# A vision tower's image pairs: router products taken before the norm's scaling, more digits beside the strips, merged retention updates, 64-row transposes

### What is the reference?

```python
y = relu(batch_norm(einsum('oc,bchw->bohw', conv1_w, x)))
wdyn = einsum('ok,bkhw->bohw', conv2_w, y) + conv2_b
h = einsum('bckhw,bkhw->bchw', unfold(x), wdyn).reshape(b, h * w, c)
h = concatenate([cls_tok, h], axis=1)
...
n = layernorm(h)
Q, K, V = xpos_rope(n @ W_Q), xpos_rope(n @ W_K, downscale=True), n @ W_V
h = h + einsum('bnm,bmv->bnv', einsum('bnd,bmd->bnm', Q, K) * D, V)   # D: gamma ** (n - m), causal
...
n = layernorm(h)
weights = n @ wr + br
sel = top_k(weights, S // 2)[:-1]
ffn = gelu(n[sel] @ w1 + b1) @ w2 + b2
h = h + n + scatter(ffn * weights[sel])
```

### Which lines change?

Router products come from the tokens less their mean, in the tile `base`; the division by the standard deviation is applied to the sums when the keys are made. They are formed ahead of the normalisation on GpSimd, and GpSimd waits until the keys are made before it goes on. Eight requests are made beside the strips, of 14, and five or six beside FFN steps; the next pair's norm stands between the last ones. In the last pair, products begin in the retention and the first four token transposes are issued in its closing slots. Retention updates the state once a slot for both chunks; the rotation is one VectorE instruction of 1024 elements for three of 512, 256 and 256. The patch transposes of a strip are eight of 64 rows instead of four of 128, into one pair of PSUM banks instead of alternating ones.

```diff
-    put("cmask", 128, (i[:, None] <= i[None, :]) * GAMMA ** -128.0)
+    causal = (i[:, None] <= i[None, :]) * 1.0
+    put("cmask", 128, np.stack([causal * GAMMA ** -256.0, causal], axis=1))
...
-        SUM_STRIPS = (1, 2, 4, 7)
-        FIRST_ASKING = NG - 5
-        TWICE, LATE = 9, 4
-        LATE_FILLS = {1: 4, 2: 5, 5: 6, 6: 7}
-        NEARLY = 5
+        PRODUCTS = (1, 2, 0, 3)
+        SUM_STRIPS = {0: 1, 1: 2, 3: 0, 4: 3}
+        ASK_STEPS = (0, 1, 2, 4, 5, 6, 7)
+        FIRST_ASKING = NG - 8
+        LATE = 4
+        LATE_FILLS = {3: 4, 4: 5, 6: 6, 7: 7}
+        SQUARE_STEPS = (5, 6, 9, 11)
+        NEARLY = NG - FIRST_ASKING
...
             def router_product(j, q):
-                pool.wait_ge(s_norm, at(j, NORMS, LQ + q + 1))
-                pool.wait_ge(s_ss, at(j, NORMS, LQ + q + 1))
-                nc.gpsimd.tensor_tensor(quarter(yraw, q), quarter(xn, q),
+                pool.wait_ge(s_cent, at(j, NORMS, LQ + q + 1))
+                pool.wait_ge(s_fin, at(j, LR, 0))
+                nc.gpsimd.tensor_tensor(quarter(base, q), quarter(xn, q),
...
+            def keys_made(j):
+                pool.wait_ge(s_chain, at(j, NCHAIN, NKEYS))
...
                 if is_last(j):
+                    router_product(j, 1)
+                    normalise(j, 1, 1)
+                    router_product(j, 2)
                     root(j, 1, 2)
-                    normalise(j, 1, 2)
+                    router_product(j, 3)
                     root(j, 1, 3)
-                    for q in range(LQ):
-                        router_product(j, q)
+                    keys_made(j)
+                    normalise(j, 1, 3)
                     for q in range(LQ):
                         base_quarter(j, q)
...
             def involution(j):
                 jn = (j[0], j[1] - 1)
+                for q in PRODUCTS[:3]:
+                    router_product(jn, q)
                 root(jn, 1, 2)
+                router_product(jn, PRODUCTS[3])
+                normalise(jn, 1, 0)
+                root(jn, 1, 3)
+                normalise(jn, 1, 1)
+                keys_made(jn)
                 normalise(jn, 1, 2)
                 normalise(jn, 1, 3)
+                for q in range(LQ):
+                    base_quarter(jn, q)
...
-                        act.wait_ge(s_w, at(j, LQ, LQ))
+                        act.wait_ge(s_ss, at(j, NORMS, NORMS))
...
-                nc.vector.tensor_tensor(to1, src, table(cos_t, 4), ALU.mult)
-                nc.vector.tensor_tensor(halves(to2, 0), halves(src, 1), table(sin_t, 2), ALU.mult)
-                nc.vector.tensor_tensor(halves(to2, 1), halves(src, 0), table(sin_t, 2), ALU.mult).then_inc(s_rot, 1)
+                nc.vector.tensor_tensor(terms[:, 2 * ring:2 * ring + 2, :].rearrange("p t (g n) -> p t g n", g=4),
+                                        src.unsqueeze(1).broadcast_to(shape),
+                                        trig[:, :, 2 * t:2 * t + 2, :].rearrange("p t c n -> p t (c n)")
+                                        .unsqueeze(2).broadcast_to(shape), ALU.mult).then_inc(s_rot, 1)
...
-                for c in range(2):
-                    ch = 2 * t + c
-                    dve.wait_ge(s_state, at(j, CH + 1, ch + 1))
-                    nc.vector.scalar_tensor_tensor(P[:, ch % PRING, :], P[:, (ch - 1) % PRING, :], GAMMA ** 128.0,
-                                                   ps[:, 3, 64 * c:64 * c + 64], ALU.mult, ALU.add).then_inc(s_state, 1)
+                now = 2 * t % PRING
+                nc.vector.scalar_tensor_tensor(P[:, now:now + 2, :],
+                                               P[:, (2 * t - 1) % PRING:(2 * t - 1) % PRING + 1, :].broadcast_to([128, 2, D]),
+                                               GAMMA ** 256.0, ps[:, 3, 0:128].rearrange("p (c d) -> p c d", c=2),
+                                               ALU.mult, ALU.add).then_inc(s_state, 1)
...
+                dve.wait_ge(s_rstd, at(j, NORMS, NORMS))
+                roots = st[:, :, 4, :].rearrange("p q (u c) -> p u q c", u=2)
+                link(j, nc.vector.tensor_tensor(wt[:, :, 1:COLS].rearrange("p u (q c) -> p u q c", q=LQ),
+                                                wraw[:, :, :].rearrange("p u (q c) -> p u q c", q=LQ), roots, ALU.mult))
...
-                        pe.wait_ge(s_patch, at(j, NG, g - 1))
+                        pe.wait_ge(s_patch, at(j, NG, g))
                         for b in range(WB):
-                            last = nc.tensor.transpose(p_patch[g % 2][0:K, 128 * b:128 * b + 128],
-                                                       xblk[:, b, HS * g:HS * g + nh + 2, :].rearrange("p r s -> p (r s)"),
-                                                       const("ident"))
+                            for u in range(2):
+                                us = slice(64 * u, 64 * u + 64)
+                                last = nc.tensor.transpose(p_patch[0:K, b, u, :],
+                                                           xblk[us, b, HS * g:HS * g + nh + 2, :].rearrange("p r s -> p (r s)"),
+                                                           const("ident")[us, us])
...
-                for c in range(2):
-                    for u in range(2):
-                        last = mm(ps[64 * u:64 * u + 64, 3, 64 * c:64 * c + 64],
-                                  src[:, 1, c, 64 * u:64 * u + 64],
-                                  V[:, t % VRING, c, 64 * u:64 * u + 64], start=True, stop=True)
+                for u in range(2):
+                    us = slice(64 * u, 64 * u + 64)
+                    mm(ps[us, 3, 0:128].rearrange("p (c d) -> p c d", c=2), src[:, 1, 0, us],
+                       V[:, t % VRING, 0:1, us].broadcast_to([128, 2, D]), start=True, stop=False)
+                for u in range(2):
+                    us = slice(64 * u, 64 * u + 64)
+                    last = mm(ps[us, 3, 64:128], src[:, 1, 1, us], V[:, t % VRING, 1, us], start=False, stop=True)
...
+                    if k > NSLOT and is_last(j):
+                        for n in (2 * (k - NSLOT) - 2, 2 * (k - NSLOT) - 1):
+                            fill(j, 1, n, pa[:, n % 2, :], ahead=1)
```

More of the change, by code:

```diff
@@ L43, in _layout @@
     at = 0
-    for name, n in (("ident", 128), ("cmask", 128), ("tri", 128), ("ones", 128), ("ymask", 64),
+    for name, n in (("ident", 128), ("cmask", 256), ("tri", 128), ("ones", 128), ("ymask", 64),
                     ("tmask", HS * WS), ("sel", 3 * PR * PC), ("blocks", 128),
@@ L243, in vit_tower @@
         wt = sb("wt", [128, 2, COLS])
+        wraw = sb("wraw", [128, 2, CH])
         key = sb("key", [128, 2, 2, COLS], i32)
@@ L369, in vit_tower @@
         CLS_STRIPS = (6, 7, 8, 10, 11, 12)
-        NCHAIN = 71
+        NCHAIN, NKEYS = 72, 7
         NORMS = 2 * LQ
@@ L452, in _ @@
             assert 16 * loads[0] == N_SETUP_LOADS
-            for n, tab in enumerate((cos_t, sin_t)):
-                sp.dma_start(tab[:, :, :], tables[n, :, :, :]).then_inc(s_tab, 16)
+            for n in range(2):
+                sp.dma_start(trig[:, n, :, :], tables[n, :, :, :]).then_inc(s_tab, 16)
             def first():
@@ L585, in ffn @@
                 if more:
-                    for q in (0, 1, 2):
+                    for q in (0, 1):
                         centre(nx, 0, q)
-                    root(nx, 0, 0)
-                    normalise(nx, 0, 0)
-                    for q in (1, 2, 3):
+                    for q in range(LQ):
                         root(nx, 0, q)
@@ L633, in involution @@
                 for g in range(NG + 1):
-                    if norm2 and g == 2:
+                    if norm2 and g == 1:
                         square((j[0], j[1] - 1), 1, 3)
@@ L707, in retention, with ffn @@
                 if is_last(j):
-                    square(j, 1, 3)
-            def ffn(j, more):
-                if not more:
                     for n in range(NFILL // 2):
                         read_fill(j, 1, n, pa[:, n % 2, :])
+            def ffn(j, more):
                 for k in range(NQ + 1):
-                    if more and 4 <= k < 4 + LQ:
-                        square((j[0], j[1] + 1), 0, k - 4)
+                    if more and k in SQUARE_STEPS:
+                        square((j[0], j[1] + 1), 0, SQUARE_STEPS.index(k))
+                    if not more and k == 1:
+                        square(j, 1, 3)
                     if k < NQ:
@@ L780, in ln_sum, with ln_half_sum @@
                 nc.vector.tensor_scalar(st[:, q, 1, :], st[:, q, 0, :], 1.0 / D, None, ALU.mult).then_inc(s_mean, 1)
+            def ln_half_sum(j, q, h):
+                m = LQ + q
+                dve.wait_ge(s_h2, at(j, NSLOT, NSLOT // LQ * q + 2 * (h + 1)))
+                dve.wait_ge(s_norm, at(j, NORMS, m + 1 - LQ))
+                cs = slice(CQ // 2 * h, CQ // 2 * (h + 1))
+                part_sum = nc.vector.tensor_reduce(stat(q, 0)[:, :, cs], quarter(X, q)[:, :, cs, :], AX.X, ALU.add)
+                if h:
```

(46 more changed lines are left out.)

79 lines of the change are left out of this document (34 added, 45 removed).

### What does the profiler show before the change?

The page is one execution under the profiler, slowest core; times in us unless marked ns, Lnnn a source line. Parts: engine busy times, 40 slices in busy tenths (PEclk is TensorE's granted clock), DMA queues, the critical chain, the costliest instruction groups (busy, mean ns, idle before and its releaser), DMA issues. The chain is left out here.

```text
span 682.5 us, 21487 instructions
## 1 busy us (share of the span) xinstructions
PE 566.5 (83%) x8664; PEld 445.1 (65%) x8664; DVE 511.8 (75%) x1179; ACT 339.8 (50%) x652; POOL 362.7 (53%) x255
## 2 busy tenths in 40 slices
PE   3982399999887989899888989899879998873876
PEld 2662277757766778668666777668757777752655
DVE  1442788966888789866797789866798789867576
ACT  3742244466566633486456633485557523332244
POOL 0001674899138446899039346898039347878000
PEclk9997599999998999999797999999898999987589
DMA  6326111001171411002161411002260410000005
GB/s 194 145 70 128 22 64 63 2 2 60 59 134 62 96 34 64 2 12 69 48 125 63 95 34 64 2 12 70 62 110 2 94 33 3 2 2 1 1 2 124
DMA packets 77669, 38.09 MB, mean 56 GB/s; under 512 B 69382, under 2 KB 76166, under 8 KB 76294
## 3 DMA queue, kind: packets, MB, share of 16 engines
q1 hardware_dynamic: 77314, 36.02, 20.4%
q10 hardware_dynamic: 260, 0.72, 0.3%
HBM read 19.95 MB, written 16.78 MB: 54 GB/s over the span
## 5 line engine op out<-in xcount | busy, mean ns | idle before, releaser
L489 POOL TENSOR_TENSOR st<-st,half 128x16 f32<-128x16 f32 x32 | 96.7, 3021 | 19.6 <-DVE st L787 19.3
L516 POOL TENSOR_TENSOR qk<-terms 128x256 f32<-128x256 f32 x64 | 47.8, 746 | 103.2 <-DVE terms L979 103.2
L722 ACT ACTIVATE terms<-ps,b1t 128x512 f32<-128x512 f32 x128 | 80.5, 683 | 37.3 <-PE ps L1495 37.3
L484 POOL TENSOR_TENSOR xn<-X,st 128x1024 f32<-128x1024 f32 x23 | 43.8, 1905 | 94.9 <-DVE st L780 94.9
L677 ACT ACTIVATE V<-pa 128x256 f32<-128x256 f32 x61 | 23.5, 385 | 126.3 <-DVE terms L979 108.6
L1495 PE MATMUL ps<-xT,w1t 64*128 64x256 f32 x512 | 79.7, 435 | 0.0
L815 DVE TENSOR_TENSOR taps<-ps,cst 126x320 f32<-126x320 f32 (+1 forms) x104 | 45.5, 479 | 43.7 <-PE ps L1313 43.4
L1527 PE MATMUL pa<-w2t,terms 128*64 128x64 f32 x2048 | 78.3, 232 | 0.0
L1527 PEld LDWEIGHTS pa<-w2t,terms 128*64 128x64 f32 x2048 | 75.5, 148 | 0.0
L1352 PE MATMUL pa<-wproj,xT 64*128 64x192 f32 x488 | 57.6, 354 | 20.5 <-ACT V L677 18.7
L1352 PEld LDWEIGHTS pa<-wproj,xT 64*128 64x128 f32 x488 | 40.1, 190 | 26.4 <-issue 23.9
(11 more groups left out here) (178 smaller groups left out, 1248.1 us busy)
## 6 DMA issues: line engine op xcount, KB each, us to landing
X<-h_scratch SPq DMA_DIRECT2D x32, 256.0 KB, 4.9
out_dram<-yraw SPq DMA_DIRECT2D x32, 256.0 KB
h_scratch<-strip SPq DMA_DIRECT2D x48, 160.0 KB, 1.8
sq<-in_x_dram SPq DMA_DIRECT2D x7, 1024.0 KB, 5.0
yraw<-in_x_dram SPq DMA_DIRECT2D x1, 1024.0 KB, 6.9
cos_t<-in_position_tables_dram SPq DMA_DIRECT2D x1, 1024.0 KB, 5.4
sin_t<-in_position_tables_dram SPq DMA_DIRECT2D x1, 1024.0 KB, 7.5
cst<-in_small_constants_dram ACTq DMA_DIRECT2D x1, 695.5 KB
```

The source lines that it names most:

```text
L484: nc.gpsimd.tensor_tensor(quarter(xn, q), quarter(X, q), each_feature(stat(q, 1)), ALU.subtract).then_inc(s_cent, 1)
L489: nc.gpsimd.tensor_tensor(st[:, q, 4, :], st[:, q, 3, :], half[:, 0:2 * CQ], ALU.pow).then_inc(s_rstd, 1)
L516: nc.gpsimd.tensor_tensor(o[:, :, 0, :, :], a[:, :, 0, :, :], b[:, :, 0, :, :], ALU.subtract)
L722: nc.scalar.activation(hid[:, k % 2, h, :, :], ps[:, 2 * (k % 2):2 * (k % 2) + 2, 256 * h:256 * h + 256], ACT.Gelu_apprx_tanh, bias=b1t[:, ...
```

### What were the times without the change?

| what | value |
|---|---|
| time, median of 3 runs | 680.95 us (680.65 to 685.5) |
| the profiled execution's own time | 684.27 us |
| its span | 682.5 us |
| TensorE busy / weight loads | 566.5 us (83%) / 445.1 us |
| VectorE busy | 511.8 us (75%) |
| ScalarE busy | 339.8 us (50%) |
| GpSimd busy | 362.7 us (53%) |
| TensorE busy in 610 to 640 us | 16.8 of 30 us |

### What did the forecast say?

It took the last pair to be bound by one VectorE chain, other FFNs by TensorE waiting for digits, retention by TensorE and VectorE alike; -16, -12, +6, -5 and -8 us summed to -35, giving 646 us, 80% range 630 to 664.

### Faster or slower?

Change in run time: -7.4%.

The changed kernel takes 631.3 us (median of 4 runs, 630.12 to 633.44) against 680.8 us, a ratio of 0.9264 with a 95% interval of 0.9228 to 0.9300: faster, by 49.5 us. The profiled executions have spans of 682.5 and 629.1 us, 53.4 us apart; that of the kernel before was 3.5 us above its median, so the table shares out 3.9 us more than the medians differ by. Cut at the first TensorE instruction of each stage (strips begin with the products that make the taps), this difference falls into these places; the table is worked out from the start times of such instructions in the two timelines.

The account below looks back on a forecast made before the run.

Parts of the forecast that it names:

- The last pair, forecast -16 us: Last pair's VectorE chain: keys near 611 us, made in about 2.5 us instead of 8.5; first digit about 16 us earlier.
- The remark that freed reads let TensorE keep pace: Last pair: the FFN's reads no longer wait for router sums, so TensorE should keep pace; no separate size given.
- The price of a busy GpSimd: Last pair's keys: about 2.5 us while GpSimd stands still, instead of the 8.5 us before.
- The other FFN stages, forecast -12 us: Other three FFNs: TensorE waits for digits; three of eight requests leave each for strips, 4 us for each FFN.
- The keys' wait for the last root among the strips, forecast +6 us: Strips with a router: keys wait for the last root, costing 2 us a pair, +6 us.
- The patch transposes, forecast -8 us: Strips: transposes take 0.66 us; half as many columns save about 0.15 us in each of 52 strips.
- Retention, forecast -5 us: Retention, 64 slots: state updates lose one of two instructions, key-value products grow by half their columns; about -5 us.
- The strongest way to slower: TensorE stalls 0.8 us in 39 strips, wider products cost 0.15 us in 64 slots, tail's 16 us kept; about 706 us.

### Why was the prediction right?

It said 646 us, 630 to 664; the kernel takes 631.3. Direction and bounds were right, the measured time 1.3 us inside the lower bound, and the gain, 35 us by the forecast, was 49.5.

**Main cause.** The gain has two large parts, some 20 us each of the 53.4 us between the two profiled executions. In the last pair the chain of digits starts earlier: its first digit comes 10.1 us behind the first FFN product instead of 22.0. Three FFN stages, which the next pair's norm shares with the router, fell from 48.8, 49.6 and 48.8 us to 42.5 each, most of it by the norm's new place among the requests. Putting the number of requests and the norm's place back there alone made the changed kernel 20.0 us slower, 651.34 us; the norm's place alone, 17.9 us, with 14.6 us between the profiled executions in these stages. Putting only the last pair's router products back behind the roots cost 14.8 us; only letting GpSimd work beside the last pair's keys cost 11.8 us. These two make 26.6 us, more than the 19.8 us that the last pair gained, and aren't to be added.

**The last pair, forecast -16 us: the mechanism was right.** It was that products ahead of the roots and keys beside an idle GpSimd start the digits some 16 us sooner, and that the end follows. Counted from the start of the last retention, the first digit came 15.7 us sooner (at 75.3 us instead of 91.0): 8.9 us by keys that begin earlier, 6.7 by keys that take 1.8 us instead of 8.5, where the forecast had 10 and 6. Of these, 3.7 us lie in the retention itself, where the early transposes are issued (what those gave alone wasn't run). The other 4.0 us of the 19.8 lie behind the first digit, 43.6 us to the last add instead of 47.6, and the forecast had nothing for them. The clock has a part in them: in five runs whose last pair is that of the changed kernel, the stage took 59.3 to 61.7 us at a granted clock of 0.91 to 0.87, with its first digit at the same place, against 58.5 us at 0.94. The remark that freed reads let TensorE keep pace was no separate gain: that part alone, put into the kernel before, left it at 681.19 us against 680.43. The price of a busy GpSimd, about 6 us in the forecast, was 6.7 between the two kernels. It was 9.8 when GpSimd's work was brought back beside the keys of the changed kernel: five of their instructions were held there, in the kernel before three and part of a fourth.

**The other FFN stages, forecast -12 us, measured -19.7: mis-sized, and credited to the smaller half of the cause.** The forecast took TensorE's waits for counts, 28.2 us in all and 17.4 of them in these stages, and counted 4 us a stage for the three requests that leave it. The waits did go, from 5.8 us a stage to some 1.2. But with eight requests beside the strips and the old place of the norm, where they are as short, the stages took 46.7 to 48.1 us, only 0.7 to 2.4 less than before: TensorE then stood 3.8 to 4.0 us a stage at a gelu. The norm's new place, which the forecast didn't count, gave the other 4.3 to 5.6 us. VectorE runs requests and norm in one order, and ScalarE runs squares and gelus in another; TensorE reaches the transposes of the next pair's tokens at a fixed step. If the norm comes late, TensorE stands at the transposes or at a gelu behind a waiting square. In the first of these stages the norm's first variance sum comes at 13.0 us and TensorE's first token transposes at 19.9; with the norm's old place they come at 18.1 and 25.3, in the kernel before at 19.9 and 27.2. Whether the new place would pay with five requests beside the strips is open: in the two runs that were to show it, five of the FFN's requests stood ahead of the norm instead of two, its first sum came at 14.7 us instead of 7.3, and the stages took 59.9 to 64.4 and 76.4 to 76.7 us.

**The keys' wait for the last root among the strips, forecast +6 us: it didn't come.** In all three router stages the keys' first instruction follows the strip's two masks without idle time (for one, the masks start at 159.34 and take 0.88 us, and the keys start at 160.14). The strips became 1.8 to 4.6 us shorter although eight requests lie beside them, and not by the transposes alone: with whole transposes put back they took 36.5 us each, against 36.3, 39.1 and 37.8 before.

**The patch transposes, forecast -8 us: right for the strips.** With four transposes of 128 rows and their two banks back alone the kernel took 642.82 us, 11.5 more. Of this 8.8 us lie in the strips and the first stage, 0.17 us for each of 52 strips, where the forecast had 0.15; the last FFN's 3.2 us go with its clock, and three runs that keep the 64-row transposes show as much. The next group starts 0.30 us behind the transposes instead of 0.58, so not all of the shorter pitch came through. Eight products on 64 rows each take half the time of four on 128, which fits pairs that run side by side. The Trainium skill, page "TensorEngine Tiling (Array Packing)", section "Key Properties", says that different tiles of the array can load weights and multiply in parallel; the pitch agrees. The expectation of the experiment gave the later strips too little, 0 to 1.5 us a stage: 1.7 to 2.0 came through there.

**Retention, forecast -5 us, measured -1.4 in the three stages that compare cleanly.** The state update fell from 0.46 to 0.28 us, and VectorE saves 3.4 us a stage. But TensorE, busy 58.1 of 64.5 us there, works 1.6 us longer (the products of keys and values take 0.54 us a slot instead of 0.45), and the stage gains 0.8 us at best. That both engines bound it was said; the sum let VectorE's saving weigh too much. The merged rotation, on which the forecast put no time, and the merged update weren't run apart.

**The strongest way to slower** was a stall of 0.8 us in each strip. With the digits, a strip in the changed kernel goes at 2.65 us (164.41 to 167.06 from transposes to transposes), and no such stall shows; only the strip with the keys is longer, 3.87 us, and that one took 4.72 before.

### What carries over to other kernels?

Removing a wait is not yet a gain: with three requests fewer in the FFN, TensorE's wait for counts fell by 4.7 us a stage, but the stage by 0.7 to 2.4, since TensorE then stood at a gelu behind a square of a late norm. Where two chains share an in-order engine (here requests and the next norm), the order matters as much as the amount: the stage took 48.8 us before, 46.7 to 48.1 with the requests moved alone, and 42.5 us with the norm moved forward as well. Ahead of a chain that nothing hides, look at what GpSimd does beside VectorE: letting it wait 2 us there saved 11.8 us. A division that is the same for a whole row can wait until the rows are summed, which here took 2.4 us products out from behind the roots.

### What did the runs show of the hardware?

VectorE's short instructions on the keys took as long as the GpSimd instructions beside them. Undisturbed, the last pair's integer operations on 128 x 66 keys take 0.20 to 0.23 us; beside GpSimd's base sums (9.23 us for four, 2.31 each) they take 2.23 to 2.29 us, one per GpSimd instruction: they end at 582.31, 584.64, 586.91 and 589.20, and the GpSimd instructions, at even pitch, at 582.2, 584.5, 586.8 and 589.1. So a short instruction isn't slowed by a factor but held to the end of the long one. The Trainium skill, page "SBUF — State Buffer", section "Who interferes with whom", says that VectorE in a mode that uses both of its ports contends with GpSimd, that whoever issues first gets the shared pair for the whole instruction, and that the other fully blocks; it also says that a VectorE instruction with two inputs in SBUF contends with a GpSimd instruction that reads SBUF. The trace agrees on the length of the block, 2.23 to 2.29 us beside 2.31, for instructions with one input and with two; in which mode those with one input ran, no run here shows. Not all of VectorE's work is held: the first compare of a digit, which takes its thresholds from PSUM, took 0.64 us at 580.98 in the changed kernel, beside a GpSimd scaling that ran from 580.68 for 1.90 us, and as long at 630.25 in the kernel before, when GpSimd was idle.
